# Filler matmuls, vector products and one tile's final norm moved within the rounds of an eight-round coupling network

### Which function is being tuned?

```python
x = layernorm(x + attn(x) @ Wfc.T)
gf = global_net(x.mean(axis=1))             # one number per sequence
out = x
for _ in range(3):
    tf = coupling_net(out)                  # 1024 -> 1024 -> 512 -> 256 -> 1, gelu, gelu, gelu, sigmoid
    c = 0.1 + range_ * (0.7 * gf + 0.3 * tf - 0.5) * 2
    out = out + c * twist(out)              # twist swaps and negates quarters of the 1024 columns
x = layernorm(x + out)
```

### What does the change do?

On TensorE, each round after the first has three fillers instead of two ahead of cycle two's layer 2, and every round three instead of two ahead of cycle three's; the fillers inside the layers are regrouped, and two instead of one follow the last layer 4 (`n > 0`). On VectorE, products 5 to 7 leave the loop of cycle three, so that all eight stand ahead of the second coupling of the round, which opens cycle three. The final norm of a round's fourth tile moves from the end of the next round to cycle two of the round after that, between the third and the fourth product; its store moves with it, behind the gather of the round. ScalarE's order follows.

```diff
@@ tensor_program
                 layer4(q)
-                for i in f[2:4]:
+                for i in f[2:5]:
                     dense(i)
...
-            layer2(q + 1, range(0, 2))
+            layer2(q + 1, range(0, 4))
             for i in f[0:1]:
                 dense(i)
-            layer2(q + 1, range(2, 5))
+            layer2(q + 1, range(4, 8))
             for i in f[1:2]:
                 dense(i)
...
-            layer4(q + 1)
-            for i in f[4:6]:
+            layer4(q + 1)
+            for i in f[3:6]:
                 dense(i)
...
-            if n > 0:
-                for i in f[5:6]:
-                    dense(i)
+            for i in f[9:11]:
+                dense(i)
@@ vector_program, cycle_three
-                if 1 <= k <= 3:
-                    second_product(n, [4 + k])
@@ vector_program, rounds
             cycle_two(n)
-            second_product(n, [0, 1, 2, 3, 4])
+            second_product(n, [0, 1, 2])
+            if n >= 2:
+                final_v(4 * (n - 2) + 3)
+            second_product(n, [3, 4, 5, 6, 7])
             coupling(3 * n + 1)
             cycle_three(n)
-            for j in prev[0:3]:
-                final_v(j)
+            if n > 0:
+                for i in range(3):
+                    final_v(4 * (n - 1) + i)
             coupling(3 * n + 2)
-            for j in prev[3:4]:
-                final_v(j)
+        final_v(4 * (NB - 2) + 3)
@@ scalar_program, rounds
+            if n >= 2:
+                final_a(4 * (n - 2) + 3)
             gelu2(q + 1)
...
             tanh(q + 2)
-            for j in prev[3:4]:
-                final_a(j)
@@ sync_program, rounds
+                if n >= 2:
...
+                    store_out(j - 1)
...
                 store_out(j + 2)
-                store_out(j + 3)
             gather_g(n)
         j = 4 * (NB - 1)
         load_s(j)
         load_s(j + 1)
+        store_out(j - 1)
```

More of the change, by code:

```diff
@@ L419, in tensor_program @@
                 layer4(q)
-                for i in f[2:4]:
+                for i in f[2:5]:
                     dense(i)
-                f = f[4:]
+                f = f[5:]
             else:
@@ L434, in tensor_program @@
                 f = f[6:]
-            layer2(q + 1, range(0, 2))
+            layer2(q + 1, range(0, 4))
             for i in f[0:1]:
                 dense(i)
-            layer2(q + 1, range(2, 5))
+            layer2(q + 1, range(4, 8))
             for i in f[1:2]:
                 dense(i)
-            layer2(q + 1, range(5, 8))
+            layer3(q + 1)
             for i in f[2:3]:
                 dense(i)
-            layer3(q + 1)
-            for i in f[3:4]:
+            layer4(q + 1)
+            for i in f[3:6]:
                 dense(i)
-            layer4(q + 1)
-            for i in f[4:6]:
+            layer2(q + 2, range(0, 3))
+            for i in f[6:7]:
                 dense(i)
[L450 to L453, removed]
-                    dense(i)
-            if n > 0:
[L456 to L464, removed]
+            layer2(q + 2, range(3, 6))
+            for i in f[7:8]:
+                dense(i)
+            layer2(q + 2, range(6, 8))
+            for i in f[8:9]:
+                dense(i)
             layer3(q + 2)
@@ L618, in scalar_program @@
             f = [IDX[("YZ"[i // 8], n + 1, i % 8)] for i in range(16)] if n + 1 < NB else []
-            prev = [4 * (n - 1) + i for i in range(4)] if n > 0 else []
+            prev = [4 * (n - 1) + i for i in range(3)] if n > 0 else []
             more = n + 1 < NB
@@ L627, in scalar_program @@
                 tanh(q)
-                f = f[2:]
+                for i in f[2:3]:
+                    evict(i)
+                gelu_next(q + 1, 0)
+                for i in f[3:4]:
+                    evict(i)
+                gelu_next(q + 1, 1)
+                for i in f[4:5]:
+                    evict(i)
+                f = f[5:]
             else:
@@ L641, in scalar_program @@
                 a.activation(gth[:, :], TB[:, 0:2], AF.Tanh, bias=cc[:, 1:2], scale=0.5).then_inc(sGA, 1)
-                f = f[4:]
-            gelu_next(q + 1, 0)
+                evict(f[4])
+                gelu_next(q + 1, 0)
+                evict(f[5])
+                gelu_next(q + 1, 1)
+                f = f[6:]
+            for k in range(2, 6):
+                gelu_next(q + 1, k)
             for i in f[0:1]:
                 evict(i)
-            gelu_next(q + 1, 1)
+            gelu_next(q + 1, 6)
+            gelu_next(q + 1, 7)
+            if n >= 2:
+                final_a(4 * (n - 2) + 3)
+            gelu2(q + 1)
             for i in f[1:2]:
                 evict(i)
-            gelu_next(q + 1, 2)
-            gelu_next(q + 1, 3)
-            gelu_next(q + 1, 4)
+            gelu3(q + 1)
             for i in f[2:3]:
[L653 to L662, removed]
                 evict(i)
@@ L665, in scalar_program @@
             if more:
-                gelu_first(n + 1, 0)
-                gelu_first(n + 1, 1)
+                for k in range(3):
+                    gelu_first(n + 1, k)
+            for i in f[3:4]:
+                evict(i)
+            if more:
+                gelu_first(n + 1, 3)
             gelu_next(q + 2, 0)
-            for i in f[6:7]:
+            for i in f[4:5]:
                 evict(i)
             gelu_next(q + 2, 1)
-            if more:
-                gelu_first(n + 1, 2)
-            for i in f[7:8]:
+            gelu_next(q + 2, 2)
+            for i in f[5:6]:
                 evict(i)
[L676 to L679, removed]
             gelu_next(q + 2, 3)
@@ L683, in scalar_program @@
             gelu_next(q + 2, 4)
-            for i in f[0:1]:
+            for i in f[6:7]:
                 evict(i)
+            gelu_next(q + 2, 5)
             if more:
                 gelu_first(n + 1, 5)
-            gelu_next(q + 2, 5)
+            gelu_next(q + 2, 6)
             if more:
                 gelu_first(n + 1, 6)
-            gelu_next(q + 2, 6)
-            for i in f[1:2]:
+            gelu_next(q + 2, 7)
+            for i in f[7:8]:
                 evict(i)
@@ L695, in scalar_program @@
                 gelu_first(n + 1, 7)
[L696 to L704, removed]
             gelu2(q + 2)
-            for i in f[0:1]:
+            for i in f[8:9]:
                 evict(i)
             gelu3(q + 2)
-            for j in prev[0:3]:
+            for j in prev:
                 final_a(j)
@@ L713, in scalar_program @@
             tanh(q + 2)
-            for j in prev[3:4]:
-                final_a(j)
-            for i in f[1:2]:
+            for i in f[9:11]:
                 evict(i)
+        final_a(4 * (NB - 2) + 3)
         for i in range(4):
@@ L1143, in sync_program @@
                 j = 4 * (n - 1)
-                load_s(j)
-                load_s(j + 1)
+                if n >= 2:
+                    load_s(j)
+                    load_s(j + 1)
+                    store_out(j - 1)
+                else:
+                    load_s(j)
+                    load_s(j + 1)
                 load_s(j + 2)
```

### Where does the old version spend its time?

How to read it: one execution, slowest core, us unless ns; L and a number is a source line. 1 busy time by engine, 2 the same in 40 slices (tenths; PEclk the granted TensorE clock), 3 DMA queues, 4 the chain that set the end, 5 groups by cost and what they waited for, 6 DMA issues and landing times.

```text
span 1292.0 us, 22265 instructions; the slowest of 8 cores (1272.0 to 1292.0 us)
## 1 busy us (share of the span) xinstructions
PE 1068.2 (83%) x5914; PEld 530.8 (41%) x5914; DVE 686.3 (53%) x1216; ACT 764.0 (59%) x2065; POOL 150.6 (12%) x381
## 2 busy tenths in 40 slices
PE   1376999999999999999958788989998999898640
PEld 0133555555555555555524443334333434343210
DVE  0000566666666566666636638274656556574752
ACT  0123766757666667766746556566676766676541
POOL 1000000000000000000100000221212213130401
PEclk9778999999999999999979989999999999999865
DMA  9967646666565676638792120305050505040314
GB/s 161 163 93 93 119 118 149 134 172 106 136 120 131 174 130 148 133 111 198 130 218 82 59 66 0 75 9 139 25 150 15 164 1 164 1 132 1 131 57 155
DMA packets 190488, 140.93 MB, mean 109 GB/s; under 512 B 134664, under 2 KB 163592, under 8 KB 188432
## 3 DMA queue, kind: packets, MB, share of 16 engines
q1 hardware_dynamic: 187424, 117.58, 37.9%
q0 software_dynamic: 2944, 21.92, 9.8%
HBM read 94.24 MB, written 50.38 MB: 112 GB/s over the span
## 4 chain that ended last, share of the span: by engine, by line
PE 55%; DMA 12%; DVE 9%; issue 8%; ACT 8%; SPq 7%; DVEq 1%; ACTq 0%; POOLq 0%; POOL 0%
PE D L318 34%; DMA v_scr<-Vs 6%; PE S L340 5%; PE S L237 3%; SPq L1053 3%; PE T L340 3%; PE AV L340 3%; DMA KX<-Ks 2%; DMA wv<-wv 2%; PE AV L265 2%; PE X L356 2%; DMA sL<-s_scr 2%; ACT Pe L481 2%; PE D L356 1%; SPq L1044 1%
## 5 line engine op out<-in xcount | busy, mean ns | idle before, releaser
L481 ACT ACTIVATE Pe<-S,nm 128x128 bf16<-128x128 f32 x512 | 180.9, 369 | 141.2 <-DVE nm L728 140.8
L318 PE MATMUL D<-xT,w 128*128 128x512 bf16 x768 | 186.7, 382 | 3.9 <-ACT Z L510 3.7
L318 PE MATMUL D<-wv,xT 128*128 128x512 bf16 x512 | 125.6, 393 | 51.8 <-DMA wv<-wv 28.9
L340 PE MATMUL S<-h,w 128*128 128x512 bf16 x384 | 118.7, 391 | 50.6 <-ACT h L550 50.5
L728 DVE TENSOR_REDUCE nm<-S 128x4 f32<-128x512 f32 x128 | 87.9, 687 | 127.7 <-PE S L237 125.9
L747 DVE CAST attT<-AV 64x256 bf16<-64x256 f32 x128 | 53.5, 418 | 170.1 <-ACT attT L523 169.0
L318 PE MATMUL D<-wfc,attT 128*128 128x512 bf16 x512 | 127.4, 394 | 14.1 <-DVE attT L747 14.1
L318 PE MATMUL D<-xT,wq 128*128 128x512 bf16 x512 | 122.7, 385 | 5.7 <-ACT Vs L493 5.7
L318 PE MATMUL D<-xT,wk 128*128 128x512 bf16 x512 | 119.7, 379 | 0.0
L318 PEld LDWEIGHTS D<-xT,w 128*128 128x128 bf16 x768 | 74.8, 98 | 94.8 <-issue 8.8
L516 ACT ACTIVATE PT<-T 128x512 bf16<-128x512 bf16 x128 | 76.4, 597 | 57.7 <-PE T L250 57.3
(11 more groups left out here) (127 smaller groups left out, 1769.8 us busy)
## 6 DMA issues: line engine op xcount, KB each, us to landing
xr<-xr SPq DMA_DIRECT2D x32, 512.0 KB, 4.8
s_scr<-s SPq DMA_DIRECT2D x32, 512.0 KB, 3.2
sL<-s_scr SPq DMA_DIRECT2D x32, 512.0 KB, 5.2
out<-oT SPq DMA_DIRECT2D x32, 384.0 KB, 4.4
xT<-xT POOLq DMA_DIRECT2D x8, 1024.0 KB, 10.5
v_scr<-Vs SPq DMA_DIRECT2D x128, 64.0 KB
V<-v_scr SPq DMA_DIRECT2D x128, 64.0 KB
QX<-Qs SPq DMA_DIRECT2D x32, 256.0 KB, 5.4
```

What stands on the lines that cost most here:

```text
L318: mm = te.matmul(out, l, r, start=(k == 0), stop=(k == 7))
L340: mm = te.matmul(L2B[m][:, :], w2[:, k * 512 + m * 128: k * 512 + m * 128 + 128], h1[q % 2][:, k * 512:(k + 1) * 512], start=(k == 0), sto ...
L481: ins = a.activation(Pe[u % 2][:, g * 128:(g + 1) * 128], S[u % 2][:, g * 128:(g + 1) * 128], AF.Exp, bias=nm[:, j:j + 1], scale=1.0, accu ...
```

### How long did it take before?

| what | before |
|---|---|
| timed runs, us | 1321.91 (median), 1298.76 (lowest), 1425.35 (highest) |
| profiled execution, us | 1293.58 (span of its slowest core 1292.0) |
| PE, ACT, DVE, POOL busy, us | 1068.2, 764.0, 686.3, 150.6 |
| PE busy in 62 us of the rounds (1012 to 1074), granted clock | 57.49, 0.97 |
| PE busy from 1199 to 1251 (last round) | 32.03, granted clock 0.77 |
| PE busy from 1251 to 1292 (the end) | 0.00 |
| filler matmuls (line 318, D<-xT,w) | 768, 382 ns mean |
| final norm's vector operation (line 845) | 32, 752 ns mean |

### What happened to the run time?

The kernel now needs 3.0% less time.

| | before | after |
|---|---|---|
| timed runs, us | 1298.76, 1299.15, 1321.91, 1425.35 | 1257.59, 1259.80, 1264.30, 1267.26 |
| profiled execution, us (slowest core) | 1293.58 (core 3) | 1264.30 (core 7) |

The change makes the kernel faster: the ratio is 0.9698, interval 0.9661 to 0.9735, which is 34 to 44 us of 1299. (Two of the four runs before were disturbed; the ratio leaves them out.)

A forecast was written before the change was run, and what follows sets the result against it. TensorE was taken to set the time in the rounds. Gains of 19 us in seven rounds, 3 us in the last and 5.4 us at the end sum to 27 us from about 1296 us: 1269 us, within 1257 to 1288.

The forecast's parts named there:

- The bound: In the rounds TensorE sets the time, busy almost throughout, stopping mainly at the heads of cycles two and three.
- The mechanism: In cycle three, VectorE's product between the blocks makes TensorE wait 1.64 us; moving the products takes that away.
- the term: Slow matmuls behind a wait in cycle three, some 1.5 us a round, most of which would go.
- The residual gap: Ahead of cycle three's first h1, some 2.5 us stay, as G comes 1.5 to 2 us later.
- The price of the products: On VectorE before the second coupling, three products (six operations) take 4.1 us, against 4.06 us of idle time.
- The norm: The final norm's two operations move ahead of the second coupling on VectorE and take 1.5 us there.
- What it gave per round: A gain of 2.7 us in each of seven rounds, 19 us.
- The last round: A gain of 3 us in the round without fillers, bound by VectorE in cycle three.
- The end: Behind the last round, the gather no longer waits for the fourth tile's load, norm and store: some 5.4 us go.
- The strongest way to no gain: VectorE without slack delays cycle three, TensorE idles 4 us there each round at a lower clock; only the tail gains, 1290 us.
- The fillers: At cycle two's head, a third filler of 1.8 us covers TensorE's wait of 1.31 us, with no work added.

### Why was the prediction right in direction and short in size?

The main cause of the measured gain is the place of three of the B products on VectorE, which stood between the blocks of cycle three and made TensorE wait. With those three products alone moved ahead of the second coupling, the kernel ran at 0.9777 of its time, and the rounds took 453.8 instead of 479.5 us: 25.7 of the 32.4 us that the whole change took off the rounds. Put back into cycle three's loop in the changed kernel, they cost 18.8 us (447.1 to 465.9). By either order they are the largest of the parts that were measured so; the change without its fillers was not run.

- **The bound was right.** The prediction said that TensorE sets the time in the rounds and loses it at the heads of cycles two and three and between cycle three's blocks. Busy times stayed, and TensorE's idle time ahead of layer 2 fell from 50.6 to 25.7 us.
- **The mechanism was right.** It said that a product between the blocks of cycle three makes TensorE wait, and counted 1.64 us of wait and 1.5 us of slow matmuls there. With the products alone moved, two waits of 1.65 us became 0.18 us, and a round lost 3.3 us there. The slow matmuls (granted clock 0.50 for 3.4 us) stand where other rounds before have the second wait of 1.65 us: on core 3 with them (1045.64 to 1053.65) and on core 0 without them (1030.84 to 1038.85) cycle three's fourth block begins 8.01 us after its first. So the term had the right size, but waiting for VectorE was behind it, and not the clock.
- **The residual gap was mis-sized.** The prediction had G of cycle three 1.5 to 2 us later and a gap of some 2.5 us left ahead of its first block, in all seven rounds. In the five of them in which the norm stands among the products, G came 1.0 us later (22.2 us after the first coupling instead of 21.2) and the gap was 1.38 to 1.41 us; in the two rounds before those it was at most 0.12 us. The price of the products was right: 4.1 us against 4.06 us of idle time, and with them alone moved G came 0.05 us late. The norm was priced at 1.5 us and took 1.3 us (from the first product to G 11.73 us with it, 10.42 us in the second round, without it), and the sum had not counted that its place divides the eight products into two groups, which take 0.37 us less than one group of eight (10.42 us against 10.79 us with the products alone moved). Operations on VectorE overlap a little: those of the products start 0.60 to 0.79 us apart, at a duration of 0.69 us, those of the norm 0.66 us apart at 0.75 us. The Trainium skill's page "VectorE: DVE Perf Modes", under the TRN2 errata, has (N+151)/0.96 for an fp32 addition of two tensors, 691 ns at N = 512; the trace agrees for the duration of one (0.69 us), and the formula doesn't give the distance of two.
- **A term was left out.** Waits of fillers for a bank (an output buffer that ScalarE must empty), 0.2 to 1.6 us in some rounds before, because ScalarE did the fourth tile's norm ahead of their eviction, were not in the sum. With that norm alone moved they vanished.
- **What it gave per round.** Predicted 2.7 us for each of seven rounds, 19 us, though the prediction's own terms (1.31 + 1.25 + 1.64 + 1.5 - 2.5) add to 3.2 us; measured on core 0 between 3.4 and 5.2 us, 30.5 us in all (59.5, 61.7, 62.2, 62.8, 62.3, 61.7, 61.4 to 54.8, 56.9, 58.3, 58.3, 58.3, 58.3, 56.2). A round with the norm among its products and no bank wait before gave 3.4 us; the first two, without that norm, gave 4.7 and 4.8 us, and the seventh 5.2 us: TensorE waits at its end anyway, so that the filler that moved there makes that stretch 0.3 us longer and not 2.0. The last round was to give 3 us and gave 1.7 on core 0 (19.2 + 28.6 to 22.2 + 23.9 us, the stretches between its three couplings); with the products alone it gave 3.1, so the norm among them takes some 1.3 us back in this round without fillers.
- **The end gave 2.1 us, not 5.4.** The step that failed is that an earlier issue is an earlier landing. The issue did come 5.4 us earlier relative to G, but the 6 KB store of the gather now goes out right behind three tiles' output stores, and what waits for it follows 4.89 us later instead of 2.05. Over the eight cores (medians) the issue comes 5.3 us earlier, the wait for the store is 2.3 us longer, and all that follows takes 0.9 us longer. With the norm alone moved the wait for the store grew as well but not the rest, and the end gave 3.1 us; where the 0.9 us come from stays open.
- **The strongest way to no gain did not come.** VectorE without slack was to hold cycle three back by 4 us a round. It is without slack (no idle time before the second coupling), yet the wait is 1.4 us, and the granted clock there stayed at 1.00.
- **The fillers were the part that misled.** That a third filler covers the wait of 1.31 us is right, and alone it is worth nothing: with the fillers alone the kernel took 0.9987 of its time, as TensorE's 8.4 us less of waiting for the gelu's output h was paid back with 12.2 us more of waiting put down to ScalarE's evictions (core 0, 350 us of the rounds): the two fillers at a round's end need their banks back while ScalarE does the fourth tile's norm. With the norm out of the way both together took 13.6 us off the rounds.

The rounds gave 32.4 us where 22 were predicted and the end 2.1 where 5.4 were: the two errors have opposite signs, and that they partly cancel in the sum is luck. The rounds and the end add to 34.5 us, the timed runs to some 39 us of 1299. The interval of the ratio reaches down to 34 us; what is left lies within the spread of the attention part between executions and can't be put down to a part of the change.

### What carries over to other kernels?

Price a reordering by what the waiting engine sees: three products that stood between a producer's blocks cost the consumer two full waits, and the same products were nearly free in the 4.06 us in which their engine waited anyway. A filler that covers a wait must also get its buffer back: look at what stands ahead of its eviction on the evicting engine before adding one. Where three reorderings are made together, run each alone and each left out (here the fillers were not left out by themselves); the pair of fillers and norm was worth 13.6 us and its halves 3.2 and 0.5.

### What did the runs show of the hardware?

A small transfer queued behind large ones was slow though issued early: 4.89 us in place of 2.05 us. Stretch of the end after the change, core 7, and the wait for the same store before, core 3 (start and end, length, busy times of the engines, granted clock, DMA share, GB/s):

```profile
1228.00:1232.00 4.00, 0.00 (x0) 0.00 (x0) 0.94 (x2) 0.39 (x1) 0.00 (x0) 0.50 0.98 294
...
1262.60:1264.65 2.05, 0.00 (x0) 0.00 (x0) 0.00 (x0) 0.00 (x0) 0.00 (x0) 0.50 0.63 240
```

The 16 DMA engines were 98% busy with the output stores of three tiles and a tile's load around the issue of the gather's store at 1229.75, and the sync queue then waited 4.2 us for it. Before, they were 63% busy, with one tile's store ahead of it. The Trainium skill's page "DMA: Bandwidth & Descriptors", under "Queues, rings and completion order", says that each DMA engine consumes the descriptors of one issuing engine's ring in order; the 4.89 us against 2.05 us agree with that, though no run here put the gather ahead of the stores to show it.

In the kernel before, TensorE's granted clock fell to the lower level (0.50, 1.2 GHz) in 27 of 56 stretches between second and third coupling, 25 times for 3.4 us (here core 3) and twice for 6.8 us. Each fall began within 1.0 us of the end of the second of cycle three's waits, after 1.25 and 1.65 us without a matmul; the other 29 stretches had the same two waits and no fall, so what decides it is not shown. In all kernels with the products moved, it stayed at the upper level (1.00, 2.4 GHz) in all 56, here core 7 after the change:

```profile
1048.60:1052.00 3.40, 3.40 (x10) 1.23 (x9) 3.23 (x7) 1.99 (x4) 0.00 (x0) 0.50 0.01 2
...
1090.05:1118.57 28.52, 26.74 (x122) 11.54 (x121) 14.51 (x24) 22.20 (x37) 0.00 (x0) 1.00 0.18 53
```

Where TensorE would have waited for VectorE anyway, a fall of 3.4 us cost nothing: from the second round on the stretch took 34.98 us with it and without it. The two falls of 6.8 us made it 36.0 us.

The time to the first coupling, all of it in code that no kernel here changes, differed by up to 16 us between cores of one execution (757 to 773 us in the kernel before). A gain of 30 us is better read from the rounds than from the span of one core.
